# A bounds check in place of spare rows for the empty slots of a scatter-add

### What does this kernel compute?

```python
x = x + masked_linear(layernorm(x))            # (2048, 1024) float32
h = layernorm(x)
_, top_idx = top_k(h @ W_gate + b_gate, 2)
y_all = relu(einsum('bsd,edh->bseh', h, W_e) + b_e)
x = x + take_along_axis(y_all, top_idx[..., None], axis=2).mean(axis=2)
```

### What was edited?

The adds get a lower bound for the row number, N_TOK - 1 = 2047, and a flag that makes a row beyond the bound be skipped and not be an error. The last block's two half adds get the same, counted in half rows. Empty slots thus add nothing anywhere. The spare rows stay in the output tensor, and are still cleared.

```diff
                 eng.indirect_dma_start(out, bass.IndirectOffsetOnAxis(ap=tok_col(b), axis=0),
-                                       xb[:, b % 2, :], None, bounds_check=N_TOK + P - 1,
+                                       xb[:, b % 2, :], None, bounds_check=N_TOK - 1, oob_is_err=False,
                                        compute_op=ALU.add).then_inc(l_add[b % 2], 16)
...
                     eng.indirect_dma_start(halves_out, bass.IndirectOffsetOnAxis(ap=tok_half[:, n:n + 1], axis=0),
-                                           xb[:, b % 2, n * HALF:(n + 1) * HALF], None, bounds_check=NH * (N_TOK + P) - 1,
+                                           xb[:, b % 2, n * HALF:(n + 1) * HALF], None, bounds_check=NH * N_TOK - 1, oob_is_err=False,
                                            compute_op=ALU.add).then_inc(l_add[b % 2], 16)
```

### What does the profiler show before the change?

How to read it: one execution, slowest core, us unless ns; L and a number is a source line. 1 busy time by engine, 2 the same in 40 slices (tenths; PEclk the granted TensorE clock), 3 DMA queues, 4 the chain that set the end, 5 groups by cost and what they waited for, 6 DMA issues and landing times.

```text
span 673.9 us, 11049 instructions
## 1 busy us (share of the span) xinstructions
PE 656.2 (97%) x3415; PEld 533.4 (79%) x3415; DVE 296.8 (44%) x563; ACT 346.6 (51%) x437; POOL 273.5 (41%) x254
## 2 busy tenths in 40 slices
PE   6999999999999999999999999999999999999993
PEld 4676777888878788888888888888888888888882
DVE  5896688877796555261442630442442420000000
ACT  6876854768685444444344435453545354535430
POOL 2023122235473355525453535354535553444331
PEclk9999999999999999999999999999999999999998
DMA  9991955698863489799798897788697986344323
GB/s 343 408 407 47 366 212 199 241 338 299 299 215 155 175 238 275 176 246 246 213 171 238 221 201 174 185 272 197 150 287 181 227 203 137 47 83 74 52 38 56
DMA packets 72564, 139.68 MB, mean 207 GB/s; under 512 B 40640, under 2 KB 40640, under 8 KB 72512
## 3 DMA queue, kind: packets, MB, share of 16 engines
q1 hardware_dynamic: 25776, 92.85, 38.9%
q0 software_dynamic: 11376, 37.23, 25.4%
q10 hardware_dynamic: 35360, 8.92, 8.8%
HBM read 87.59 MB, written 46.14 MB: 198 GB/s over the span
## 4 chain that ended last, share of the span: by engine, by line
PE 96%; DMA 1%; ACT 0%; SPq 0%; issue 0%; POOLq 0%; DVE 0%
PE psO L491 85%; PE psT L781 3%; PE psT L524 2%; PE psT L491 2%; PE psO L524 1%; PE psG L597 1%; DMA xb<-data_t 1%; PE psS L578 1%; PE psT L565 0%; PE psT L609 0%; POOLq L51 0%; PE psT L586 0%; DVE w_stage L1407 0%; ACT xT L871 0%; ACT wT L885 0%
## 5 line engine op out<-in xcount | busy, mean ns | idle before, releaser
L491 PE MATMUL psO<-slots,xT 128*128 (+1 forms) x1872 | 431.4, 391 | 0.0
L491 PEld LDWEIGHTS psO<-slots,xT 128*128 128x128 f32 x1872 | 349.7, 188 | 71.5
L491 PE MATMUL psO<-wT,xT 128*128 128x512 f32 x624 | 152.3, 397 | 0.0
L1143 ACT ACTIVATE xb<-psO 128x512 f32<-128x512 f32 x78 | 46.7, 598 | 204.2 <-PE psO L491 199.3
L491 PEld LDWEIGHTS psO<-wT,xT 128*128 128x128 f32 x624 | 114.4, 188 | 25.0 <-issue 2.7
L1395 DVE CAST slots<-raw 128x1024 fp32r<-128x1024 f32 x56 | 48.1, 859 | 191.6 <-DMA raw<-L_ffn_W_e 81.6
L1763 POOL DMA_INDIRECT rows_out<-xb,tok_of x36 | 61.5, 1710 | 170.5 <-ACT xb L1143 164.9
L1757 POOL TENSOR_TENSOR xT<-x2T,xT 128x1024 fp32r<-128x1024 f32 x38 | 95.7, 2518 | 44.7 <-ACT xT L1105 30.4
L1397 DVE TENSOR_TENSOR slots<-raw,slots 128x1024 fp32r<-128x1024 f32 x56 | 72.8, 1301 | 1.9
L1056 ACT ACTIVATE psO<-bias_slot 128x512 f32 (+1 forms) x78 | 47.0, 602 | 39.2 <-ACT xb L1143 20.2
L1101 ACT ACTIVATE x2T<-turned 128x2048 uint16<-128x2048 uint16 x17 | 42.8, 2515 | 0.0
(11 more groups left out here) (239 smaller groups left out, 546.4 us busy)
## 6 DMA issues: line engine op xcount, KB each, us to landing
raw<-L_ffn_W_e SPq DMA_DIRECT2D x56, 512.0 KB, 5.2
x_rows<-x SPq DMA_DIRECT2D x16, 512.0 KB, 4.6
xb<-data_t SPq DMA_DIRECT2D x12, 512.0 KB, 4.3
mask_stage<-mask_blocks SPq DMA_DIRECT2D x8, 512.0 KB, 11.7
w_stage<-weight_t SPq DMA_DIRECT2D x8, 512.0 KB, 12.2
row_stage<-L_attn_weight SPq DMA_DIRECT2D x8, 512.0 KB, 10.6
xr<-L_attn_data SPq DMA_DIRECT2D x8, 512.0 KB, 5.8
x_planes<-planes_even SPq DMA_DIRECT2D x8, 512.0 KB, 3.0
```

The costliest lines, as they stand in the source:

```text
L491: last = eng.matmul(psum, xT[:, p, a, kt, :], moving(b, kt), start=(i == 0 and kt == 0 and not seeded), stop=(i == len(PASSES) - 1 and kt ...
L1143: eng.activation(xb[:, b % 2, n * HALF:(n + 1) * HALF], psO[:, n, :], ACT.Relu, scale=1.0 / TOP_K).then_inc(c_out, 1)
```

### How fast was the old version?

| | before |
|---|---|
| median of 3 runs | 675.42 us (674.53 to 675.52) |
| the profiled execution, its time | 675.64 us |
| the profiled execution, its span | 673.9 us |
| PE busy | 656.2 us (97%) |
| POOL busy | 273.5 us (41%) |
| share of PE in the chain that ended last | 96% |
| bytes of POOL's DMA queue | 37.23 MB |
| all DMA traffic from 620 to 633 us | 42 GB/s |
| last DMA traffic | in the slice 669.5 to 670.0 us |

### Faster or slower?

Run time stayed within half a per cent, down by 0.31%.

The changed kernel takes 673.09 us (median of 22 runs, 672.43 to 675.52), the one before 675.16 us (22 runs beside them). The ratio is 0.9969, with a 95% interval of 0.9961 to 0.9976: faster by 0.31%, or 2.07 us. The profiled execution took 673.79 us, with a span of 672.1 us, 1.8 us less than the span before.

What follows compares the result with a forecast made beforehand. PE was taken to bound the kernel where the adds run, so only the end counts: 1.6 us from sooner landing plus 0.2 us from an earlier start, 675.42 - 1.8 = 673.6 us, range 672.5 to 674.8.

Steps and rivals of the forecast that it cites:

- Where PE sets the time, the saved traffic is worth nothing: Middle of the kernel: removing at most 3.7 MB of POOL's 37.23 MB gains nothing, as ACT's `xb` writes wait for PE's matmuls.
- The last block is empty: Last of 39 worst-case blocks: most likely holds no token, so its add, now moving 128 half rows, afterwards moves nothing.
- The slower gather: Gather at 624.0 us, 3.1 us to landing: if an empty add lands like it, the gain is 1.1 us, inside 0.2%.
- the landing term: Last add at the kernel's end: empty, it lands after 2.6 to 3.6 us, not 4.7; 1.6 us counted in the sum.
- the start term: Last add starts 1.6 us after its `xb` half is ready; a queue emptying sooner gives back 0.2 us in the sum.
- The way to a slower kernel: Last add: skipping lengthens POOL's instruction from 1.56 to 2.52 us, landing no sooner, giving 676.4 us; chance of slower 0.04.

### Why was the prediction right, and which terms of its sum were off?

**The main cause.** The kernel ends with an indirect DMA that adds half a block into the output rows. Nothing overlaps with it. Its block is there for the worst case and holds no token in this input: before the change it moved 128 half rows (0.26 MB) into spare rows, and landed 4.7 us after its start; now it moves nothing and lands after 2.7 us. With the skip put into this one transfer alone the kernel took 672.95 us, beside 675.25 us for the kernel before and 673.09 us for the whole change. With the skip in all blocks but the last it took 675.03 us, no gain clear of noise.

**Where PE sets the time, the saved traffic is worth nothing.** The prediction took this from PE's 97% busy share and its 96% of the chain of waits. It held: 3.14 MB less in the blocks ahead of the last gave a time ratio of 0.9995 (0.9986 to 1.0005), no difference clear of noise, and taking away nearly all of their adds, 16.7 MB more than the change does, gave 672.88 us, the same as the change within 0.2 us.

**The last block is empty.** The prediction argued this from a gather that moved nothing visible, and from 39 blocks being a worst case. With the skip in the last block alone POOL's queue moved 0.52 MB less (37.23 to 36.71), 128 rows of 4 KB, so every slot in it is empty. The prediction didn't see that the three blocks ahead of it are empty as well: with the change their adds move 0.00 MB. PE spends about 44 us on these four blocks (an estimate from 22.03 us for two of them), over twenty times what the change gains.

**The size of the gain at the end.** The prediction took the landing of an empty add from two late gathers of the kernel before that moved nothing, and counted a gain of 1.6 us, the middle of 1.1 to 2.1 us. Measured were 2.7 us to landing, 1.1 us behind the instruction, in the change as well as with the skip in the last block or in the last half add alone: a gain of 2.0 us, near the upper bound. The slower gather, at 624 us with 3.1 us to landing, was a poor model. An add was still in flight when it began (619.66 + 6.2 = 625.9 us). Where that add was full, the same gather landed in 3.1 us before, in 2.9 us with the skip in the last half add alone, and in 2.2 us with the skip in the last block alone; where the add ahead moved less and had landed before the gather began, it landed in 2.2 us in all three profiles. Whether the add in flight is the reason isn't shown. Ahead of the last half add nothing was in flight in any profile.

By the Trainium skill's page "DMA: Bandwidth & Descriptors", section "Anatomy of one DMA — SWDGE (gpsimd) path", a transfer costs about 2.0 us fixed plus its bytes at 436 GB/s; an estimate from that page for the 262144 bytes of the half add is 0.6 us for the bytes. The trace doesn't agree for this adding transfer of 128 half rows: its bytes cost 4.7 - 2.7 = 2.0 us, or 131 GB/s, and the measurement decides.

**The step that failed.** The prediction expected a few tenths, 0.2 us in the sum, from an earlier start of the last add, "from a queue that empties sooner". There was none. From the last half of `xb` being ready to the start of the last add it took 1.6 us in all six profiles: in the kernel before and the one after, in the three with the skip in only part of the adds, and in the one with next to no adds ahead of the last block. It made no difference whether the first half add was in flight until 665.3 us (before) or had landed by 659.75 + 2.7 = 662.5 us (after). So it isn't the queue. The first half add starts only 0.87 us after its data (658.88 to 659.75 in the profile after); what makes the second 0.7 us slower to start wasn't tried and stays open.

**The sum.** The predicted gain of 1.8 us stood against a measured 2.07 us: the landing term was too small by 0.4 us, the start term too large by 0.2 us. The two errors partly cancel, and that is luck. They leave half of the 0.5 us between the predicted 673.6 us and the measured 673.09 us. The other 0.26 us come from the time it was taken off: the kernel before stood at 675.42 us, the median of 3 runs, and took 675.16 us in 22.

**The way to a slower kernel** was a skip that makes POOL's instruction longer. It didn't come: the median add instruction took 1.604 us before and 1.606 us after, and the last one 1.56 us in both.

### What carries over to other kernels?

In a kernel that one engine bounds, look at what is left when this engine has stopped: a transfer there costs its whole time to landing, and one that serves only padding can be made empty. Here padding transfers ahead of that cost nothing that shows while they hid behind the bound engine: 3.14 MB of them left out gave no gain. Ask as well what the bound engine itself spends on the padding: four empty blocks keep PE busy for about 44 us here (an estimate), beside the 2 us of the empty transfer; whether they can be left out wasn't tried. The time of an empty transfer can be read ahead of the change from transfers of the same queue that skip everything already; take the median of several such rows and look at what is in flight beside each, since the slowest here was off by 0.9 us.

### What did the runs show of the hardware that wasn't expected?

- A slot that the bounds check skips still makes a packet: the packets of POOL's queue stayed at 11376 while 3.66 MB went, and packets under 512 B rose by 1024. The issuing instruction stays as long (1.6 us), so an empty indirect add of 128 slots costs 2.7 us from start to landing, with 0.0 MB moved, both for slots of 2 KB (the last half add, full 4.7 us) and of 4 KB (the add at 642 us, full 5.7 us).
- The profile page's line on HBM read and written doesn't follow these adds: it shows 87.59 and 46.14 MB before, and the same with nearly all adds taken away, when the DMA total fell from 139.68 to 119.29 MB.
- The 0.26 MB of a half add cost 2.0 us at the end of the kernel, 131 GB/s. The DMA engines move them unevenly: 66 GB/s from 667.5 to 668.5 us in the kernel before, and then 188 GB/s until 669.5 us.
